# Taking 29 constant products out of TensorE's order of work in a four-block kernel

### Which function is being tuned?

```python
def reference(x, ...):                       # x: (8, 512, 256) float32
    x = layernorm(x + attn(x))               # linear attention: q * cumsum(k * v), then Wo
    x = layernorm(x + ffn0(x))               # down(silu(gate(x)) * up(x)), integer weights with scales, HID 704
    x = layernorm(x + ssm(x))                # layernorm, mamba2 (8 heads, state 64) + mlp 256 -> 1024 -> 256 + residual
    x = layernorm(x + ffn1(x))               # down(silu(gate(x)) * up(x)), ternary weights with scales, HID 704
    return x

def _L1_ffn_ref(x, gate_w, up_w, down_w, gate_s, up_s, down_s):
    g = jnp.einsum('th,ih->ti', xf, gate_w) * gate_s
    u = jnp.einsum('th,ih->ti', xf, up_w) * up_s
    hdn = jax.nn.silu(g) * u
    out = jnp.einsum('ti,hi->th', hdn, down_w) * down_s
```

### Which lines change?

Three entries go from TensorE's order of work: 23 constant products ahead of the second down product of the first feed-forward block, three ahead of the fifth up product of the last block's first half, and three ahead of the last down product. All else stays: the 20 and 8 constant products at the start, the other engines' orders, the bank of each result.

```diff
@@ -104,16 +104,16 @@
         ("warm", "k0", 8), ("k", 0), ("v", 0), ("q", 0), ("out", 0), ("k", 1), ("v", 1), ("q", 1), ("tr", 0),
...
-        ("up0", 1, 3), ("up0", 1, 4), ("up0", 1, 5), ("hs", 0), ("warm", "down0_1", 23), ("down0", 1), ("small", 0),
+        ("up0", 1, 3), ("up0", 1, 4), ("up0", 1, 5), ("hs", 0), ("down0", 1), ("small", 0),
         ("bc", 0, 0), ("bc", 0, 1), ("bc", 0, 2), ("join", 0), ("z", 0, 0), ("hs", 1), ("spread", 0), ("xturn", 0),
...
-        ("up1", 0, 0), ("up1", 0, 1), ("branch", 1), ("up1", 0, 2), ("up1", 0, 3), ("tq", 1), ("warm", "up1_0_4", 3),
+        ("up1", 0, 0), ("up1", 0, 1), ("branch", 1), ("up1", 0, 2), ("up1", 0, 3), ("tq", 1), 
         ("up1", 0, 4), ("up1", 0, 5), ("up1", 1, 0), ("up1", 1, 1), ("up1", 1, 2), ("down1", 0), ("up1", 1, 3),
-        ("down1", 1), ("up1", 1, 4), ("up1", 1, 5), ("down1", 2), ("warm", "down1_3", 3), ("down1", 3), ("join", 1),
+        ("down1", 1), ("up1", 1, 4), ("up1", 1, 5), ("down1", 2), ("down1", 3), ("join", 1),
     ],
```

### What does the profiler show before the change?

How to read it: one execution, slowest core, us unless ns; L and a number is a source line. 1 busy time by engine, 2 the same in 40 slices (tenths; PEclk the granted TensorE clock), 3 DMA queues, 4 the chain that set the end, 5 groups by cost and what they waited for, 6 DMA issues and landing times.

```text
span 133.7 us, 2755 instructions; the slowest of 8 cores (132.2 to 133.7 us)
## 1 busy us (share of the span) xinstructions
PE 119.9 (90%) x981; PEld 95.0 (71%) x981; DVE 104.7 (78%) x218; ACT 92.4 (69%) x170; POOL 68.3 (51%) x114
## 2 busy tenths in 40 slices
PE   6875978999989998999999999999999899999610
PEld 4663867897878887967668356478888788888400
DVE  1268879958898999999999999899877534689860
ACT  3363098999999959561439999965976736965421
POOL 8500030075059150695379979972664505476760
PEclk9999999999999999999999999999999999999996
DMA  4999999995000000039910000000000000000112
GB/s 101 210 300 296 317 324 312 195 337 211 9 2 0 5 5 0 7 57 303 242 69 0 0 5 2 0 0 0 5 0 0 0 0 5 0 2 0 39 49 78
DMA packets 3984, 11.67 MB, mean 87 GB/s; under 512 B 512, under 2 KB 2048, under 8 KB 3584
## 3 DMA queue, kind: packets, MB, share of 16 engines
q1 hardware_dynamic: 3968, 11.44, 29.0%
HBM read 10.92 MB, written 0.52 MB: 86 GB/s over the span
## 4 chain that ended last, share of the span: by engine, by line
PE 54%; DVE 15%; ACT 14%; issue 6%; DMA 4%; POOL 4%; SPq 0%; POOLq 0%; DVEq 0%
PE bank L439 31%; PE bank L490 7%; DMA early<-in_xt 4%; PE bank L613 3%; PE bank L604 3%; PE bank L633 3%; ACT sg L799 2%; PE bank L628 2%; DVE early L990 2%; ACT hat L830 2%; ACT hh L815 2%; ACT xa L830 2%; DVE ffn_w L969 2%; PE bank L498 1%; ACT fc_hi L743 1%
## 5 line engine op out<-in xcount | busy, mean ns | idle before, releaser
L1275 POOL TENSOR_TENSOR hl<-h,hh 128x256 f16<-128x256 f32 x20 | 14.6, 742 | 6.0 <-ACT hh L815 5.9
L1050 DVE SCALAR_TENSOR_TENSOR h<-bank,cols,sg 128x256 f32<-128x256 f32 (+1 forms) x24 | 11.4, 480 | 5.4 <-ACT sg L799 3.9
L439 PE MATMUL bank<-th,ffn_w 128*128 128x256 f16 x66 | 12.4, 272 | 0.0
L799 ACT ACTIVATE sg<-bank,cols 128x256 f32<-128x256 f32 x20 | 9.0, 469 | 4.5 <-PE bank L439 4.3
L1257 POOL TENSOR_SCALAR ve_attn<-mv_attn 128x2 f32<-128x2 f32 x2 | 0.5, 232 | 20.5 <-DVE mv_attn L1009 20.5
L439 PE MATMUL bank<-tl,ffn_w 128*128 128x256 f16 x44 | 10.8, 272 | 0.0
L439 PE MATMUL bank<-fc_hi,ffn_w 128*128 128x256 f16 x64 | 10.6, 272 | 0.0
L439 PE MATMUL bank<-tl,up_hi 128*128 128x256 f16 x44 | 10.3, 273 | 0.0
L439 PE MATMUL bank<-th,up_hi 128*128 128x256 f16 x44 | 10.3, 272 | 0.0
L1138 DVE TENSOR_TENSOR_SCAN decay<-bank,entries 128x512 f32<-128x512 f32 x8 | 9.6, 1206 | 0.0
L439 PE MATMUL bank<-early,attn_w 128*128 128x256 f16 x72 | 8.2, 273 | 1.4 <-DVE early L961 1.4
(11 more groups left out here) (218 smaller groups left out, 392.2 us busy)
## 6 DMA issues: line engine op xcount, KB each, us to landing
stage_c<-in_dn SPq DMA_DIRECT2D x2, 768.0 KB, 11.2
stage_a<-in_up SPq DMA_DIRECT2D x1, 1408.0 KB, 7.9
stage_b<-in_fc SPq DMA_DIRECT2D x1, 1024.0 KB, 20.1
stage_a<-in_fc SPq DMA_DIRECT2D x1, 1024.0 KB, 9.3
stage_a<-in_up0b SPq DMA_DIRECT2D x1, 896.0 KB, 9.9
decay<-in_wssm SPq DMA_DIRECT2D x1, 776.0 KB, 14.8
early<-in_xt SPq DMA_DIRECT2D x2, 256.0 KB, 5.4
stage_a<-in_up0a SPq DMA_DIRECT2D x1, 512.0 KB, 7.3
```

What stands on the lines that cost most here:

```text
L439: op = mm(dst, left, right, start=first and n == 0, stop=last and n == len(pairs) - 1, skip_group_check=True)
L799: nc.scalar.activation(sg[:, q % 3, :], src[:, 0:HT], ACT.Silu, scale=scale[:, 2 * p:2 * p + 1]).then_inc(f["sg"], 1)
L1050: v.scalar_tensor_tensor(out=h32[p0:P, q % 3, :], in0=src[p0:P, c0:c0 + HT], scalar=scale[p0:P, t:t + 1], in1=sg[p0:P, q % 3, :], op0=ALU. ...
L1275: g.tensor_tensor(hl[:, p, tokens(h)], h32[:, q % 3, :], hh[:, p, tokens(h)], ALU.subtract).then_inc(f["hl"], 1)
```

### What were the times without the change?

| | before |
|---|---|
| time, median of 3 runs (lowest to highest) | 135.27 us (134.57 to 137.24) |
| profiled execution: its own time | 135.43 us |
| its span, slowest core (all cores) | 133.7 us (132.2 to 133.7) |
| granted TensorE clock, mean of each core | 0.985 to 0.997 |
| TensorE products busy | 119.9 us (90%) |
| VectorE, ScalarE, GpSimd busy | 104.7, 92.4, 68.3 us |
| chain that ended last | PE 54%, DVE 15%, ACT 14%, issue 6%, DMA 4%, POOL 4% |

### Did it help?

Slower: a run takes 1.2% more time than it did.

| | before | after |
|---|---|---|
| time, median of 14 runs (lowest) | 135.54 us (134.57) | 137.10 us (136.31) |
| ratio, 95% interval | | 1.0117 (1.0084 to 1.0150) |
| profiled execution: its own time, span of the slowest core | 135.43, 133.7 us | 138.21, 136.4 us |
| spans of the other cores | 132.2 to 133.5 us | 134.2 to 135.4 us |

A forecast was written before the change was run, and what follows sets the result against it. The prediction took waits for GpSimd and VectorE, not TensorE, to set the pace at the removed products. Gains of 0, at most 0.1 and 0 to 0.1 us summed to 0 to 0.2 us: 135.2 us, range 134.4 to 137.2 us.

The forecast's parts named there:

- TensorE does not set the pace: Second down product, first feed-forward block: it waits for GpSimd's low halves and VectorE's last high half; last products at 44.63 us.
- all that follows in TensorE's order: Behind the second down product: its last products still start at about 44.6 us, so later work does not move, 0 us.
- the three constant products in the last block's first half: At 114.25 us, 0.33 us of issue; a later up product waits for VectorE's low half, so at most 0.1 us gained.
- the three ahead of the last down product: That product moves from about 127.5 to 127.2 us, but VectorE is busy until 127.65 us: 0 to 0.1 us gained.
- a fall of the clock in the emptied stretch: Half clock for some 3 us delays products about 1.6 us: 136.9 us; chance of over 2% slower 0.08.
- the emptied stretch: TensorE from 40.4 to 43.8 us without the 23: only 12 products, 1.3 us of work in 3.4 us.

### Why was the prediction wrong?

The main cause: taking out the 23 constant products also took 46 instructions (a weight load and a product each time) out of TensorE's code ahead of the jump that ends the first branch's arm. The 16 KB of code for which the jump waits were then fetched at 48.0 to 48.5 us and no longer at 46.5 to 47.0 us (core 0). The jump, started at about 47.5 us in both kernels, took 3.27 us in place of 1.83 us, and TensorE ran out of issued work at 49.6 us and stood still for 1.33 us on core 0, up to 1.95 us on another. From there TensorE carries the chain of work that ends last. Core 0 had won back 0.4 us by 54 us and ended 0.9 us later than before (span 134.2 in place of 133.3 us); over many executions the median span of a core went from 133.0 to 134.3 us. The kernel, which is timed by its slowest core, took 137.10 us in place of 135.54 us, a ratio of 1.0117 (1.0084 to 1.0150). Two kernels show that it is the place of the code and neither the work nor the clock. With all 29 products kept and 40 more in the arm that is never executed, the ratio was 1.0097 (1.0066 to 1.0128), with 1.4 to 1.8 us of the same idle time on every core and a median core span of 134.2 us. With all 29 out and 23 narrow ones put back at 11.5 us, far from the stretch, the ratio was 0.9981 (0.9945 to 1.0017), without the idle time and with a median core span of 132.8 us.

The Trainium skill has this on the page "Runtime: NRT & Kernel Launch", section "Instruction fetch mechanics": code is refilled in blocks of 16 KiB, 256 instructions, prefetched in sequence, and a taken branch whose target isn't in the current window of two pages has to wait for a fetch. The trace agrees with the block size, 33 GB/s for 0.5 us, and with the wait, 3.27 to 3.89 us of jump where the fetch came behind it and 1.43 to 1.87 us where it had come shortly ahead. The Trainium skill's page "Advanced Engine Details and Errata", section "Control Flow Timing", gives a compare-and-branch about 108 ns. The trace is near it for the entry into the arm, where nothing is skipped (0.09 us at 31.2 us), and differs for the jump at its end, whose 1.8 or 3.3 us are in the main the wait for code.

Point by point:

- That TensorE does not set the pace around the 23 products, as its next down product waits for GpSimd and VectorE: right. The last products of this down product started at 44.63 us on core 0 in the kernel after and at 44.65 us before.
- That all that follows in TensorE's order therefore stays where it is, 0 us: the step that failed. It held for 5 us, up to the end of the arm; behind it the work stood 1.35 us later on core 0 (49.63 to 50.98 us). The forecast priced products by the array's time and by the waits between engines, and took the code as always at hand. The trace of before already held the warning: on core 0 the jump took 1.83 us there and ended at about 49.4 us, and the first product behind it started at 49.63 us. So the work issued ahead covered the 1.8 us with only 0.2 us to spare.
- That taking out the three constant products in the last block's first half gains at most 0.1 us, as a later up product is held by VectorE's low half: right. The wait for VectorE is there (0.18 us on every core), and from the last transposes to the last product of the third down product it was 12.03 us before and 12.04 us after on core 0.
- That taking out the three ahead of the last down product gains 0 to 0.1 us, as VectorE is busy with the tile ahead: right. From the last product of the third down product to the last step of the last tile's statistics it was 3.24 us before and 3.16 us after on core 0.
- That the way to a slower kernel is a fall of the clock in the emptied stretch, 136.9 us: its time came close to the measured one, its mechanism did not occur. All eight cores had a granted clock of 1.00 from 40.0 to 44.6 us with 20 to 23 products in it. The measured 137.10 us lies within the stated range, 134.4 to 137.2 us, by luck, as this rival had widened it; the forecast itself was 135.2 us, a shade faster than before.

One part stays open. On one core the clock did fall, to 0.50 for about 3 us, some 0.8 us after TensorE had resumed from its 1.95 us of idle time; the emptied stretch had come 5 us earlier. At its resumption that core was 0.5 us behind core 0, and at about 56 us it was 2.2 us behind, so the fall cost it 1.7 us. It was the slowest, 136.4 us where the other seven had 134.2 to 135.4 us. In 7 of the 16 executions of the kernel after, one or two cores took 135.5 to 136.4 us, well above the median core's 134.3 us. Only one of these executions has a trace, the one told here. With the 40 products more in the arm that is never executed, so with the same idle time but a full stretch, the longest core of four executions took 134.8 us, and no clock fell between 38 and 126 us. With only the 23 taken out, so with both the idle time and the emptied stretch, no clock fell there in the one profiled execution either. So whether the emptied stretch adds something on some cores in some executions isn't shown. By the two ratios, 1.0117 and 1.0097, it would be 0.2%, by the medians, 137.1 and 136.4 us, 0.5%.

### What carries over to other kernels?

Instructions are places in the code as well as work: where a kernel has a branch, adding or removing instructions anywhere ahead of it, or in the arm not taken, can move the time by a per cent, as it did here. So look in the trace for the branch instruction, its length, and how much issued work covers it, before forecasting 0 for a change off the critical path. If a jump's fetch is late, shift the code with a few cheap instructions in an idle time ahead (here 23 narrow products), or try a shorter arm to jump over, which no run here did by itself. When a change off the path costs more than it should, look for idle time that no engine released.

### What did the runs show of the hardware?

- The length of TensorE's jump was set by when its code arrived: 0.09 us at the branch's entry, where nothing is skipped; 0.7 to 2.0 us, mostly 1.4 to 1.9, with 16 KB of code on their way 0.3 to 1.8 us ahead of it; 3.2 to 3.9 us with the transfer seen 0.8 to 1.5 us behind its start. In the last two cases the sequencer went on 2.3 to 3.0 us after the transfer was seen, on 48 of 48 cores.
- The length of code that is never executed can decide between the last two: 80 instructions more gave 1.4 to 1.8 us of idle time, and a median core span of 134.2 in place of 133.0 us.
- The granted clock was 1.00 on eight of eight cores from 40.0 to 44.6 us, with 20 to 23 products in it.
- 23 products of 32 columns took 0.73 us in all, against 2.67 us for 256 columns.
